# Attention in groups of four images with separate keys for each image, in a fused patch embedding, attention and mixture-of-experts kernel

## The edit

The attention stage goes in 16 groups of four images (two blocks of before). Within a group each image has its own 36 keys: images lie at partitions 0 and 64 of the energy and value operands, two of them in one buffer half, so the product of one image's keys with another's queries is no longer computed. The f32 energy products go from 6 of 72 keys x 144 columns for a block to 24 of 64 or 36 keys x 72 columns for a group; the value products go from 12 with 72 columns for a block to 48 with 36 columns for a group, in two parts with a projection between them; `values` writes to two halves of a bank in four products instead of two. One `mask_out` of 100 partitions x 864 serves four images. The second gate product is padded with zeros from 16 to 112 rows and comes first in its chunk. The ranks of the routing take a slot of the ring, and are copied to SBUF by ScalarE. Norm and routing behind the blocks follow the groups, in 8 batches instead of 6. The rows sent to the experts are 197 words long instead of 261. The zero pads are written by GpSimd at the start, and the two weight casts of expert 0 on ScalarE move behind the last norm.

```diff
+KEYS = 64 + SEQ
+SUP = 2 * BLK
+NSUP = NTOK // SUP
...
-ROW = Z_AT + D + TAIL
+ROW = Z_AT + D
...
-BEHIND = [((2 * g + 2) * P - 1) // BLK for g in range(NPAIR)]
-BATCH = ((0, 4), (4, 8), (8, 12), (12, 14), (14, 16), (16, 18))
+WO_AT = {((2 * g + 2) * P - 1) // SUP + 1: g for g in range(NPAIR)}
+BATCH = ((0, 4), (4, 6), (6, 8), (8, 10), (10, 12), (12, 14), (14, 16), (16, 18))
 NB = len(BATCH)
 
 
-COUNT_AT = {10: 0, 17: 1, 24: 2, 27: 3}
-PLACE_AT = {11: 0, 18: 1, 25: 2, 28: 3}
-WEIGH_AT = {14: 0, 21: 1}
-SCATTER_AT = {12: 0, 13: 1, 14: 2, 15: 3, 19: 4, 20: 5, 21: 6, 22: 7, 26: 8, 27: 9, 28: 10, 29: 11, 30: 12, 31: 13}
-BASE_AT = {15: (0,), 16: (1,), 17: (2, 3), 22: (4,), 23: (5,), 24: (6, 7)}
+PLACE_AT = {6: 0, 8: 1, 10: 2, 11: 3, 13: 4, 15: 5}
+WEIGH_AT = {7: 0, 12: 1, 14: 2}
+SCATTER_AT = {7: (0, 1), 8: (2, 3), 9: (4,), 10: (5,), 11: (6,), 12: (7, 8), 13: (9,), 14: (10, 11), 15: ()}
+BASE_AT = {8: (0, 1), 9: (2,), 10: (3,), 12: (4,), 13: (5,), 14: (6, 7)}
 BASED = sum(len(ts) for ts in BASE_AT.values())
+SCATTERED = sum(len(ts) for ts in SCATTER_AT.values())
...
-        FIRST = (("q", 0, 0), ("k", 0, 1), ("k", 0, 0), ("g", 0, 0), ("q", 0, 1), ("v", 0), ("g", 0, 1))
-
-        def items_of(n):
-
-            c, i = n // CB + 1, n % CB
-            values = (("v", n + 1),) if n + 1 < NBLK else ()
-            if c == NCHUNK:
-                return values
-            return values + ((("q", c, 0),), (("k", c, 1),), (("k", c, 0), ("g", c, 0)), (("q", c, 1), ("g", c, 1)))[i]
-
-        ORDER = {name: i for i, name in enumerate(FIRST + sum((items_of(n) for n in range(NBLK)), ()))}
+        FIRST = (("q", 0, 0), ("k", 0, 1), ("k", 0, 0), ("q", 0, 1))
+
+        def items_of(m):
+
+            c, more = m // 2, m // 2 + 1 < NCHUNK
+            values = (("v", 2 * m), ("v", 2 * m + 1))
+            ranked_ = (("r", PLACE_AT[m]),) if m in PLACE_AT else ()
+            if m % 2 == 0:
+                return values + (("g", c, 0), ("g", c, 1)) + ranked_ + ((("q", c + 1, 0), ("k", c + 1, 1)) if more else ())
+            return values + ((("k", c + 1, 0),) if more else ()) + ranked_ + ((("q", c + 1, 1),) if more else ())
+
+        ORDER = {name: i for i, name in enumerate(FIRST + sum((items_of(m) for m in range(NSUP)), ()))}
...
+            root_out(NPAIR - 2)
+            scatter(12)
             root_out(NPAIR - 1)
+            root_h(NPAIR - 2)
+            scatter(13)
+            root_h(NPAIR - 1)
             scatter(14)
-            root_h(NPAIR - 1)
             scatter(15)
...
+            def ranks_out(i):
+                src = item(("r", i))
+                need(act, slot_ready, i)
+                act.activation(ranked[:, 0:E * (BATCH[i][1] - BATCH[i][0])], src[:, 0:E * (BATCH[i][1] - BATCH[i][0])],
+                               ACT.Copy).then_inc(ranked_ready, 1)
+                act.wait_ge(ranked_ready, i + 1)
+                act.sem_inc(ring_taken, 1)
+
+            outs = {"q": query_out, "k": key_out, "g": gate_out, "v": value_out, "r": ranks_out}
...
             def normed(g):
                 act.wait_ge(nb_ready, g + 1)
                 for t in (2 * g, 2 * g + 1):
-                    act.activation(zrow[:, t, Z_AT:Z_AT + D], h[:, t, :], ACT.Identity, scale=rs[:, t, 1:2],
-                                   bias=nb[:, t:t + 1])
-                    act.activation(zrow[:, t, Z_AT + D:ROW], h[:, t, P:D], ACT.Identity, scale=rs[:, t, 1:2],
+                    act.activation(zrow[:, t, Z_AT:ROW], h[:, t, :], ACT.Identity, scale=rs[:, t, 1:2],
                                    bias=nb[:, t:t + 1]).then_inc(z_ready, 1)
...
-            def mask_out(n):
-                dve.wait_ge(energy_done, n + 1)
-                need(dve, av_done, n)
-                dve.tensor_tensor(ed[:, :, :, :], trio[0:BLK, :, 0:4 * BLK].rearrange("p j (f n) -> p f j n", f=2),
+            def mask_out(m):
+                dve.wait_ge(energy_done, m + 1)
+                need(dve, av_done, m)
+                dve.tensor_tensor(ed[:, :, :, :], trio[0:KEYS, :, 0:8 * SEQ].rearrange("p j (b x) -> p j b x", b=2),
                                   decay_v, ALU.mult).then_inc(ed_ready, 1)
 
-            def gate_mul(n):
-                c, i = n // CB, n % CB
+            def gate_mul(m):
+                c, i = m // 2, m % 2
                 if i == 0:
                     dve.wait_ge(ring_taken, ORDER[("g", c, 1)] + 1)
-                dve.wait_ge(av_done, n + 1)
-                dve.scalar_tensor_tensor(gos[0:HALF, :, n * BLK:(n + 1) * BLK], gate[c % 2][:, :, i * BLK:(i + 1) * BLK], 1.0,
-                                         ps_o.rearrange("p (f n) -> p f n", f=2), ALU.add,
-                                         ALU.mult).then_inc(go_ready, 1)
+                dve.wait_ge(av_done, m + 1)
+                for f in range(2):
+                    ins = dve.scalar_tensor_tensor(
+                        gos[0:HALF, f, m * SUP:(m + 1) * SUP].rearrange("p (x n) -> p x n", x=2),
+                        gate[c % 2][:, f, i * SUP:(i + 1) * SUP].rearrange("p (x n) -> p x n", x=2), 1.0,
+                        duo[0:HALF, :, f * BLK:(f + 1) * BLK], ALU.add, ALU.mult)
+                ins.then_inc(go_ready, 1)
...
+            gate_mul(NSUP - 1)
+            out_norm(NPAIR - 2)
+            tops(NPAIR - 2)
+            counts(NB - 2)
             out_stats(NPAIR - 1)
-            places(4)
+            h_stats(NPAIR - 2)
             out_norm(NPAIR - 1)
             tops(NPAIR - 1)
+            h_shift(NPAIR - 2)
             h_stats(NPAIR - 1)
-            counts(5)
+            places(NB - 2)
+            counts(NB - 1)
             h_shift(NPAIR - 1)
-            places(5)
+            places(NB - 1)
...
             def gates(c, f):
                 out_ = item(("g", c, f))
                 pe.wait_ge(g1_ready, c + 1)
-                pe.matmul(out_[0:HALF, 0:CHUNK], wg2_s[HALF:HALF + G, f * HALF:(f + 1) * HALF],
-                          g1[c % 2][HALF:HALF + G, :], start=True, stop=True).then_inc(ring_full, 1)
+                pe.wait_ge(pads_zero, 4)
+                pe.matmul(out_[0:HALF, 0:CHUNK], wg2_s[:, f * HALF:(f + 1) * HALF], g1[c % 2][:, :], start=True,
+                          stop=True).then_inc(ring_full, 1)
 
             def values(n):
+
                 out_ = item(("v", n))
                 for k in range(2):
-                    mm = pe.matmul(out_[0:BLK, 0:D], xnT[:, k, n * BLK:(n + 1) * BLK], wv_s[:, k, :], start=(k == 0),
-                                   stop=(k == 1))
+                    for x in range(2):
+                        at = n // 2 * SUP + x * BLK + n % 2 * SEQ + k * NTOK
+                        mm = pe.matmul(out_[64 * x:64 * x + 64, 0:D], hold1[0:HALF, at:at + 64], wv_s[:, k, :],
+                                       start=(k == 0), stop=(k == 1))
                 mm.then_inc(ring_full, 1)
...
+            def energy(m):
+
+                c = m // 2
+                if m % 2 == 0:
                     pe.wait_ge(ring_taken, ORDER[("q", c, 1)] + 1)
-                need(pe, ed_ready, n)
-                cols = slice(i * BLK, (i + 1) * BLK)
-                for f in range(2):
-                    for j in range(PAIRS):
-                        rows_ = slice(32 * j, 32 * j + 32)
-                        mm = pe.matmul(trio[0:BLK, j, f * 2 * BLK:(f + 1) * 2 * BLK], kT[c % 2][f][rows_, cols],
-                                       qm[c % 2][f][rows_, :, cols], start=True, stop=True)
+                need(pe, ed_ready, m)
+                for b_ in range(2):
+                    for f in range(2):
+                        for j in range(PAIRS):
+                            rows_ = slice(32 * j, 32 * j + 32)
+                            for x in range(2):
+                                at = m % 2 * SUP + x * BLK + b_ * SEQ
+                                keys = SEQ if x else 64
+                                mm = pe.matmul(trio[64 * x:64 * x + keys, j, (2 * b_ + f) * 2 * SEQ:(2 * b_ + f + 1) * 2 * SEQ],
+                                               kT[c % 2][f][rows_, at:at + keys],
+                                               qm[c % 2][f][rows_, :, at:at + SEQ], start=True, stop=True)
                 mm.then_inc(energy_done, 1)
 
-            def attention(n):
-                pe.wait_ge(ring_taken, ORDER[("v", n)] + 1)
-                pe.wait_ge(ed_ready, n + 1)
-                need(pe, go_ready, n)
+            def attention(m, b_):
+
+                if b_ == 0:
+                    pe.wait_ge(ring_taken, ORDER[("v", 2 * m + 1)] + 1)
+                    pe.wait_ge(ed_ready, m + 1)
+                    need(pe, go_ready, m)
                 for f in range(2):
                     for odd in range(2):
                         for j in range(PAIRS):
-                            mm = pe.matmul(ps_o[32 * j:32 * j + 32, f * BLK:(f + 1) * BLK],
-                                           vp[n % 2][:, PAIRS * f + j, 2 * HD * odd:2 * HD * (odd + 1)],
```

(145 more changed lines are left out.)

125 lines of the change are left out of this document (48 added, 77 removed).

## The computation

```python
# x: 64 images of 3x96x96, 36 patches of 16x16 each: 2304 tokens, d = 192
h = tok(x)                                   # 2304x768 @ 768x192 + b
h = h + attn(layernorm(h))
h = h + ffn(layernorm(h))                    # 8 experts, top 2, 720 slots each

def attn(x):                                 # 12 heads of 16, each image by itself
    q, k, v = silu(x @ Wq), silu(x @ Wk), silu(x @ Wv)
    decay = where(n >= m, exp(log_slope * (n - m)), 0)
    out = (q k^T * decay) v
    out = (out * sigmoid(x @ Wg1 @ Wg2)) @ Wo
    return layernorm(out) * ln_w + ln_b

def ffn(x):
    top_p, top_i = top_k(softmax(x @ gate_w.T), 2)
    pos = running count of the tokens that chose the expert
    keep = pos < 720
    # gather to slots, norm, silu(g) * u, second product, weighted sum back
```

## Where the time went without the edit

| | before |
|---|---|
| median of 3 runs | 393.84 us |
| the profiled execution | 393.5 us |
| its span | 391.5 us |
| mean granted clock of TensorE in it, share of full speed | 0.978 |
| TensorE matmul busy | 358.0 us (91%) |
| VectorE busy | 187.3 us (48%) |
| ScalarE busy | 171.0 us (44%) |
| GpSimd busy | 148.3 us (38%) |

### One profiled run, no edit

How to read it: one execution, slowest core, us unless ns; L and a number is a source line. 1 busy time by engine, 2 the same in 40 slices (tenths; PEclk the granted TensorE clock), 3 DMA queues, 4 the chain that set the end, 5 groups by cost and what they waited for, 6 DMA issues and landing times.

```text
span 391.5 us, 8701 instructions
## 1 busy us (share of the span) xinstructions
PE 358.0 (91%) x2971; PEld 310.5 (79%) x2973; DVE 187.3 (48%) x604; ACT 171.0 (44%) x438; POOL 148.3 (38%) x144
## 2 busy tenths in 40 slices
PE   4899999999999999991888999999999999999960
PEld 4799957767677677561378999999999999999960
DVE  0455665466568657777633444333434443333210
ACT  0160153365566756637424444534435454433220
POOL 3001083011272361577501344444434344443441
PEclk9999999999999999996799999999999999999996
DMA  6956899000020121121398466563727565421221
GB/s 198 281 167 180 321 409 223 8 2 2 2 96 32 57 84 43 43 97 57 98 261 255 85 146 138 137 147 70 184 30 165 115 145 135 68 21 18 27 28 19
DMA packets 27761, 44.94 MB, mean 115 GB/s; under 512 B 4211, under 2 KB 19283, under 8 KB 27731
## 3 DMA queue, kind: packets, MB, share of 16 engines
q1 hardware_dynamic: 16671, 34.12, 28.9%
q0 software_dynamic: 8640, 9.24, 13.9%
q10 hardware_dynamic: 2420, 1.19, 1.4%
HBM read 26.56 MB, written 17.97 MB: 114 GB/s over the span
## 4 chain that ended last, share of the span: by engine, by line
PE 84%; DMA 6%; issue 3%; POOL 2%; ACT 1%; DVE 1%; SPq 1%; POOLq 0%; DVEq 0%; ACTq 0%
PE bank L1247 19%; PE trio L1257 16%; PE bank L1045 9%; PE bank L1078 8%; PE trio L1247 6%; PE bank L1100 6%; PE trio L1115 5%; PE bank L1126 5%; DMA wB<-w13T 2%; DMA hold<-xT 2%; PE bank L1094 2%; PE bank L1229 2%; PE bank L1141 2%; PE bank L1142 2%; POOL slots L476 2%
## 5 line engine op out<-in xcount | busy, mean ns | idle before, releaser
L503 POOL DMA_INDIRECT out<-hold,si x48 | 76.0, 1583 | 115.3 <-ACT hold L675 104.9
L1257 PE MATMUL trio<-w_s,hold 128*120 128x192 f32 x384 | 65.1, 326 | 0.7 <-DVE hold L998 0.7
L1257 PEld LDWEIGHTS trio<-w_s,hold 128*120 128x120 f32 x384 | 62.6, 183 | 1.0 <-DVE hold L998 1.0
L998 DVE TENSOR_TENSOR hold<-hold,trio 128x360 f32<-128x360 f32 x32 | 16.9, 528 | 71.9 <-PE trio L1247 71.8
L668 ACT ACTIVATE hold<-bank 128x360 f32<-128x360 f32 x64 | 30.1, 471 | 36.0 <-PE bank L1247 34.9
L1045 PE MATMUL bank<-wT_s,hold 128*128 128x192 f32 x216 | 39.0, 340 | 6.6 <-DMA hold<-xT 6.6
L675 ACT ACTIVATE hold<-trio,wslot 120x192 f32<-120x192 f32 x48 | 20.2, 421 | 55.0 <-PE trio L1257 55.0
L1045 PEld LDWEIGHTS bank<-wT_s,hold 128*128 128x128 f32 x216 | 36.7, 198 | 7.9 <-issue 5.0
L476 POOL DMA_INDIRECT slots<-zrow,slot_at x36 | 36.4, 1012 | 11.2 <-issue 9.9
L803 DVE TENSOR_TENSOR ed<-trio,decay 72x864 f32<-72x864 f32 x32 | 33.6, 1051 | 7.5 <-PE trio L1115 7.5
L1247 PE MATMUL bank<-zA_hi,wA_hi 128*128 128x360 f32 x96 | 34.7, 362 | 1.6 <-DVE hold L998 1.0
(11 more groups left out here) (151 smaller groups left out, 664.8 us busy)
## 6 DMA issues: line engine op xcount, KB each, us to landing
hold<-xT SPq DMA_DIRECT2D x18, 384.0 KB, 3.2
slots<-zin SPq DMA_DIRECT2D x1, 6264.0 KB, 19.6
zin<-slots SPq DMA_DIRECT2D x16, 367.0 KB, 5.7
wA<-w13T SPq DMA_DIRECT2D x8, 512.0 KB, 4.3
wB<-w13T SPq DMA_DIRECT2D x16, 256.0 KB, 5.1
w_s<-w2T SPq DMA_DIRECT2D x8, 384.0 KB, 4.4
out<-h SPq DMA_DIRECT2D x3, 384.0 KB, 3.0
out<-hold,si POOLq DMA_INDIRECT x48, 4.1
```

Of the source, the lines that this page charges most:

```text
L503: pool.indirect_dma_start(out=out, in_=yo[u][:, j, :], in_offset=None, out_offset=bass.IndirectOffsetOnAxis(ap=si[u][:, j:j + 1], axis=0), ...
L998: dve.tensor_tensor(act_h[:, m, sh * MOV:(sh + 1) * MOV], silu_g[s % 2], ps_u[s % 2][:, 0:MOV], ALU.mult).then_inc(a_ready, 1)
L1257: mm = pe.matmul(ps_y[j % 2][0:SP_, 0:D], act_h[:, c, j * SP_:(j + 1) * SP_], w2_s[u][:, c, :], start=(c == 0), stop=(c == HC - 1))
```

## Forecast, written ahead of the run

It took TensorE to bound the attention stage. Smaller products -7.7 us, unhidden masks +1.6, value projections +1, later norming +2, shorter rows -1: -4.1, or 389.7 us, 8 times in 10 between 379 and 401.

## Measured

Slower: a run takes 3.5% more time than it did.

The changed kernel takes 411.4 us (median of 4 runs, 406.3 to 413.8) against 394.1 us (4 runs, 393.0 to 395.1): slower, by a ratio of 1.035, 95% interval 1.027 to 1.044.

A forecast was written before the change was run, and what follows sets the result against it.

The forecast's parts named there:

- TensorE bounds the attention stage: Attention stage: TensorE busy 16.00 of 16 us between 124 and 140 us, VectorE 11.41; only less TensorE work pays.
- VectorE's saved masks: Attention stage: the 1.05 us mask that one group saves against two blocks is worth nothing by itself.
- the smaller products save half of the ideal 0.96 us for four images: Energy and value products, six tiles at work instead of three: 0.48 us saved a group, -7.7 us in all.
- the loading of weights one after another: Value products, rival: 96 instructions take 2.5 us a group instead of 1.26, about 417 us in all; slower 0.32.
- groups without a projection behind which the mask is hidden: Attention stage: four or so groups lack a projection to cover the mask, about 0.4 us each, +1.6 us.
- the value projections 1 us: Attention stage: value projections use half the rows of the array, some +1 us.
- the tail grows by 2 us: Behind the last group: the pair of tiles before the last is normed later, +2 us.
- shorter rows give 1 us back: Tail, scatters to the experts: rows a quarter shorter take back 1 us.
- Embedding and experts stay: Embedding and experts, outside the attention stage: no change in their time.

## Looking back

### Why the prediction was wrong

It gave 389.7 us, between 379 and 401, and faster with a chance of 0.60; the kernel takes 411.4 us. The main cause is one that the sum did not have at all: TensorE's granted clock. In the profiled execution 35 us of the attention stage ran at 1.2 instead of 2.4 GHz, which costs some 17.6 us, and idle time there grew by 7.1 us; the products themselves became 10.4 us cheaper. With the early transfers cut into pieces and a few filler products where TensorE waited, the same products ran at full clock throughout the stage and the kernel took 397.8 us (395.0 to 398.1), where the changed kernel took 406.3 to 413.8. That is still not faster than before: the stage then took 119.1 us against 119.3, with 7.2 us of filler products in it, and the tail behind it was 5.2 us longer.

- That TensorE bounds the attention stage, so that VectorE's saved masks are worth nothing by themselves: right for the kernel before. VectorE's busy time fell by 12.5 us and the kernel became slower. With the shorter products TensorE no longer sets the pace in every group: among its idle times over 0.15 us in the stage, VectorE ended 3.2 us and ScalarE 2.0 us, where ScalarE ended 0.7 us and VectorE none before.
- That the smaller products save half of the ideal 0.96 us for four images, 7.7 us in all: right in direction, too small. At full clock energy and value products take 1.86 us for four images instead of 2.56, 0.70 less, or 11.2 us in 16 groups. It came nearly all from the energy products (1.30 to 0.74 us); the value products, whose instructions doubled to 96, went from 1.26 to 1.12 us only. The Trainium skill, page "TensorE: Matmul & The Clock Gate", section "Measured speedup vs the span model", has 2.38 times for three tiles at 512 columns and 6.32 times for nine tiles; with 36 to 144 columns and a weight load for each product, going from three tiles to six gave 1.8 times and 1.1 times here.
- That the strongest way to be slower was the loading of weights one after another, at 417 us: wrong as a mechanism, although the time came near it by luck. A pair of weight load and product took 0.026 us before and 0.56 / 48 = 0.012 us after.
- That groups without a projection behind which the mask is hidden give back 1.6 us, and the value projections 1 us: right in size. Waits for masks of 0.6 and 1.1 us occur, in two groups and not in four, 1.8 us in all, and the value projections take 0.05 us a group more, 0.8 us. But all idle time together rose by 7.1 us, of which the largest part, 2.5 us, was a pause that no dependency in the program explains.
- That the stage keeps its clock: this was assumed without being said, and it is the step that failed. TensorE's granted clock before was 1.00 across the stage (56.4 to 175.7 us), and nothing in the sum asked what a pause would do to it. The pause alone was tried: in the kernel before, with its old products, ScalarE was held up once so that TensorE stood for 1.76 us. The clock then was at 0.50 for 17 us with TensorE busy 17.00 of 17 us, and the kernel took 403.8 instead of 394.0 us. So it is not the new products that bring the clock down; they also ran 23 us at 1.00 when no pause came. The Trainium skill, page "TensorE: Matmul & The Clock Gate", section "HAM oscillation — how this bites in real kernels", tells of a kernel whose clock falls back when TensorE waits for DMA, and puts the penalty at half the time at the lower clock; the trace agrees (10.3 us by that sum with the pause of 1.76 us added, 9.8 measured).
- Where the pause came from: it lies inside a run of 16 products without a wait, while the DMA engines were 0.91 busy. With the clearing of the slots and the first expert's loads issued 27 us later, it came 19 us later, at 81.7 us, and lasted 4.56 us inside another run without a wait; with the transfers cut up and spread it vanished, and against the same kernel with the transfers moved but whole 9.6 us came back. So the crowded DMA engines are shown to be a part of its cause. They are not all of it, as the kernel before worked through the same crowd (1.08 from 62 to 64 us) with TensorE busy 2.00 of 2 us. That what came late were TensorE's own instructions is the likeliest link, but argued: the queue that carries instructions moved 28 packets of 16 KB instead of 18, matmuls rose from 2971 to 4253, and the new products use up their instructions at more than twice the pace (0.012 us a pair against 0.026). Besides, in four traces with such a pause the queue moved one packet at 62.9, 64.9, 84.0 and 84.8 us, and TensorE went on at 65.4, 67.4, 86.2 and 87.1 us, each time 2.2 to 2.6 us later; where the transfers went at the same time, the pause was at the same instruction.
- What brings about the second fall, at 151 us, is shown less sharply. It followed pauses of 1.49 us (ended at 135.5 us) and 0.72 us (149.6). In an execution with the early transfers moved later the clock fell at 134 us, right behind the same pause of 1.49 us and ahead of the one of 0.72. With fillers at the waits the pause of 0.72 us was still there, at 148.0 us, and the clock stayed at 1.00 from 150 to 184 us. So the pause of 0.72 us alone is not enough, and after that of 1.49 us the clock fell at once in one execution and not in the other. Which of the fillers does it was not tried.
- That the tail grows by 2 us and shorter rows give 1 us back: mis-sized. From the last value product to the first expert product it grew from 24.4 to 32.0 us, 7.6 us. Two of the nine pairs of tiles are normed and routed behind the last products, where it was one, so the last eight scatters start 13.9 us after the start of the last value products instead of 5.7 us; from the first of these eight to the last it is 0.8 us less than before, and whether the shorter rows did that was not tried. With the clock kept in the stage the tail is 29.6 us. With the rows of one tile scattered ahead of two of GpSimd's roots instead of behind them it was 32.4 us, no shorter. Putting the norm and routing of the last pair but one ahead of those of the last on three engines brought the last scatter forward by 0.2 us; the tail was 28.1 us and the time 0.9 us less, which is within the spread. The other 3.7 us stay open between the chain of the last pair and the clock, which is low there too (0.71; it was 0.79 before). That the last pair but one is projected one group later than before is the likeliest reason, but was not undone.
- Embedding and experts stay: right, within 0.2 us and 1.2 us.

### What to carry to other kernels

Where TensorE bounds a stage at full clock, price each new pause with its aftermath: here 1.8 us of standing still cost 10 us, though after a pause of 1.49 us the clock fell in one execution and not in another. Before a change that makes the instructions shorter and more numerous, look for large transfers in the same stretch, cut them up and spread them; an idle time inside a run of products without a wait, released by nothing, is the sign in the profile. Filler products at the waits that remain kept the clock up here; what they cost by themselves was not measured. Judge the new products by start-to-start times at full clock, since the total hid a saving of 10 us, and then ask which waits take that saving up: at full clock the stage was no shorter than before.

### What the runs showed of the hardware that was not expected

- The clock can stay low with TensorE fully busy: 17 us at 0.50 with 17.00 of 17 us busy after one pause, and in one execution of the changed kernel with its early transfers moved later 69 us at 0.50 with 68.5 us busy. Being busy again did not bring it back at once. The executions of that program differed from 407.7 to 427.4 us, at mean granted clocks of 0.939 to 0.871.
- Pauses of 2.5, 4.2 and 4.6 us inside a run of products that has no wait, each while or just after the early transfers kept the DMA engines busy. The first two are at the same instruction, in two kernels with the transfers at the same time; the third is at another, in the two kernels with the transfers later.
- Shorter pauses inside such a run come also with the DMA engines idle. With the transfers cut up, TensorE stopped for 0.89 us between two value products near 175 us (DMA share 0.00 from 174 to 175 us). Here too it went on some 2.3 us after a packet of the instruction queue, which moved at 172.7 us:

```profile
175.05 0.33 PE L1205 MATMUL duo<-ed,vp 36*32 36x36 f32 x19 [0.89 <-issue]
```

- A weight load and a product of 36 x 32 with 36 columns follow each other every 12 ns when they go round six tiles.
